# Attention over graphs: the weighing of a group in two pairs of chunks

**Profiler page.** The page is one execution under the profiler, slowest core; times in us unless marked ns, Lnnn a source line. Parts: engine busy times, 40 slices in busy tenths (PEclk is TensorE's granted clock), DMA queues, the critical chain, the costliest instruction groups (busy, mean ns, idle before and its releaser), DMA issues.

```text
span 2571.2 us, 59402 instructions
## 1 busy us (share of the span) xinstructions
PE 2380.3 (93%) x15168; PEld 1689.9 (66%) x15168; DVE 1922.2 (75%) x4968; ACT 1988.1 (77%) x4648; POOL 1564.1 (61%) x2014
## 2 busy tenths in 40 slices
PE   6999999898998989999599999999999999999998
PEld 5666666665666666666366776766767667676775
DVE  5887777686776778777377777777777777777776
ACT  5888878687887878888378877887778777778775
POOL 6233343333343423341289888898888888888886
PEclk9999999998999999999799999999999999999999
DMA  5443434343434344332532434234342344433422
GB/s 150 103 125 106 102 102 128 104 104 104 99 104 125 107 104 128 105 97 75 153 83 73 123 104 129 74 84 123 106 129 73 82 121 112 121 80 82 127 76 62
DMA packets 168918, 269.33 MB, mean 105 GB/s; under 512 B 26192, under 2 KB 78416, under 8 KB 168528
## 3 DMA queue, kind: packets, MB, share of 16 engines
q1 hardware_dynamic: 168528, 264.87, 39.3%
HBM read 88.61 MB, written 25.17 MB: 44 GB/s over the span
## 4 chain that ended last, share of the span: by engine, by line
PE 31%; POOL 10%; issue 5%; ACT 3%; DVE 2%; POOLq 0%; SPq 0%; DVEq 0%; DMA 0%; ACTq 0%
PE m_ps L825 11%; PE t_ps L926 9%; PE o_ps L880 5%; POOL halves L504 5%; PE s_ps L909 4%; POOL halves L499 4%; ACT probs L622 1%; POOL x L481 1%; DVE masked L809 1%; DVE pt L791 1%; PE m_ps L863 0%; ACT ht_hi L548 0%; SPq L376 0%; PE m_ps L836 0%; PE m_ps L841 0%
## 5 line engine op out<-in xcount | busy, mean ns | idle before, releaser
L809 DVE CUSTOM_DVE_ANT_0 masked<-s_ps,bias 128x512 f32<-128x512 f32 x1536 | 1048.7, 686 | 318.5 <-PE s_ps L909 274.6
L622 ACT ACTIVATE probs<-masked,neg_max 128x512 f32<-128x512 f32 x1536 | 1106.7, 721 | 204.9 <-DVE neg_max L809 183.0
L926 PEld LDWEIGHTS t_ps<-ident,probs 128*128 128x128 f32 x6144 | 719.1, 141 | 596.2 <-ACT probs L622 255.6
L926 PE MATMUL t_ps<-ident,probs 128*128 128x128 f32 x6144 | 967.5, 280 | 106.7 <-ACT probs L622 74.8
L610 ACT ACTIVATE pt<-t_ps 128x512 f32<-128x512 f32 x896 | 533.3, 595 | 281.1 <-PE t_ps L926 232.5
L909 PE MATMUL s_ps<-qk_stack 96*128 96x512 f32 x1536 | 671.2, 437 | 41.3 <-issue 24.3
L499 POOL TENSOR_TENSOR halves<-masked 128x256 f32<-128x256 f32 x768 | 547.0, 734 | 133.3 <-DVE neg_max L809 87.4
L504 POOL TENSOR_TENSOR halves<-halves 128x512 f32<-128x512 f32 (+2 forms) x576 | 476.1, 827 | 45.2
L791 DVE COPY pt<-t_ps 128x512 f32<-128x512 f32 x640 | 438.5, 685 | 69.3 <-PE t_ps L926 51.9
L880 PE MATMUL o_ps<-pt,v_sb 128*32 128x512 f32 x3072 | 411.3, 609 | 1.7 <-issue 1.7
L490 POOL TENSOR_TENSOR x<-x,update 128x512 f32<-128x512 f32 x48 | 61.3, 1277 | 561.1 <-DVE update L760 561.1
(11 more groups left out here) (76 smaller groups left out, 2916.4 us busy)
## 6 DMA issues: line engine op xcount, KB each, us to landing
qk_stack<-qk_parts SPq DMA_DIRECT2D x1152, 128.0 KB, 2.4
bias<-in_adj_dram SPq DMA_DIRECT2D x32, 1024.0 KB, 7.6
x_next<-in_x_dram SPq DMA_DIRECT2D x64, 192.0 KB, 3.1
x<-in_x_dram SPq DMA_DIRECT2D x64, 192.0 KB, 2.8
between_dram<-x SPq DMA_DIRECT2D x64, 192.0 KB, 1.9
x_next<-between_dram SPq DMA_DIRECT2D x64, 192.0 KB, 2.5
x<-between_dram SPq DMA_DIRECT2D x64, 192.0 KB, 2.9
out_dram<-x SPq DMA_DIRECT2D x64, 192.0 KB, 2.8
```

Of the source, the lines that this page charges most:

```text
L622: nc.scalar.activation(probs[:, n % 4, :], masked[:, n % 4, :], ACT.Exp, bias=neg_max[:, g.slot(), u, t:t + 1], scale=-1.0, accum_out=sums ...
L809: nc.vector.tensor_tensor_reduce(out=masked[:, n % 4, :], in0=s_ps[:, n % 2, :], in1=bias[:, g.slot(), t, :], scale=negate, scalar=BIG, op ...
L926: last = nc.tensor.transpose(t_ps[:, n % T_BANKS, c * P:(c + 1) * P], probs[:, n % 4, c * P:(c + 1) * P], ident[:])
```

**Old kernel.**

| | before |
|---|---|
| median of 3 runs | 2567.99 us (2564.72 to 2577.13) |
| the profiled execution | 2573.06 us, span 2571.2 us |
| TensorE multiplications busy | 2380.3 us, 93% |
| TensorE weight loads busy | 1689.9 us, 66% |
| ScalarE busy | 1988.1 us, 77% |
| VectorE busy | 1922.2 us, 75% |
| GpSimd busy | 1564.1 us, 61% of the span; 1073.11 us of the 1230 us from 1330 to 2560 us (layer 1) |
| mean granted clock of TensorE | 0.979 |

**Computes.**

```python
h = relu(layernorm(x))
q, k, v = h @ Wq, h @ Wk, h @ Wv              # layer 0 adds biases to all three, layer 1 to v
s = q k^T * scale + bias(adj)                 # 512 x 512 for each head
# layer 0: beta * adj, and -9e15 where adj is 0; layer 1: 2 * adj, rows without a nonzero score dropped
o = softmax(s) @ v
x = x + o                                     # layer 1: x + o @ Wo.T + bo
```

**Modification.** The four bursts of a group stand at lags 19, 21, 23 and 25 before, one at a time. After it, two stand back to back at lag 20 and two at lag 24. In steps of a group of 16 that is 4 and 8 in place of 3, 5, 7 and 9 of the next group's steps. Nothing else differs, the number of instructions included.

```diff
-LAG_WEIGH = (19, 21, 23, 25)
+LAG_WEIGH = (20, 20, 24, 24)
 LAG_COPY, LAG_OUT, LAG_NORM = 26, 29, 31
```

**Forecast.** TensorE, busy for 93% of the span, was taken to bound most steps. 160 pairs saving 24 to 37 us, less some 10 us given back, made -20 us: 2548 us, range 2522 to 2588.

**Outcome.** Slower: a run takes 0.59% more time than it did.

| | before | after |
|---|---|---|
| median of 8 runs each, taken together | 2567.1 us (2564.72 to 2577.13) | 2583.86 us (2581.3 to 2587.67) |
| after over before, as recorded (not the quotient of the two medians) | | 1.0059, 95% interval 1.0044 to 1.0075 |
| the profiled execution, span | 2571.2 us | 2583.6 us |
| TensorE multiplications busy | 2380.3 us | 2365.3 us |
| TensorE waits for probabilities (transposes, L926) | 74.8 us in 122 waits | 102.7 us in 193 waits |

The account below looks back on a forecast made before the run.

Parts of the forecast that it names:

- That joining two bursts saves TensorE time: On TensorE, a single burst costs 1.08 us, an appended one 0.85 to 0.93; a pair saves 0.15 to 0.23 us.
- That 160 of the pairs turn this into 24 to 37 us of time: All pairs but those at step 24, 160 of 192, save the kernel 24 to 37 us.
- That some 10 us are given back, mostly at step 24: Held transposes let ScalarE run dry, and short steps may wait for ScalarE or GpSimd: some 10 us, mostly at step 24.
- That in dense groups two steps of lead between scores and transposes cover most of the hold: In dense groups, the two steps between scores and transposes cover most of the about 2 us a pair holds the transposes.
- The way to the other side that the prediction named: In short steps each pair makes TensorE wait 0.35 us, saves only 0.2: about 2597 us; slower by over 0.5%: 0.22.

**Why the prediction was wrong.**

A burst is the four multiplications of L880 that weigh the values by one chunk of keys, and a pair is two of them back to back. A graph has 48 steps, one for each tile of scores; tile 22 is the one whose scores are made in step 22 and which TensorE transposes two steps later, behind the burst or pair of that step. The change makes six pairs in a graph, at steps 4, 8, 20, 24, 36 and 40.

The prediction was 2548 us, some 20 us faster; the kernel became slower by 0.59%, about 15 us. The main cause of the slowdown is the pair at step 24 of each graph, one of six. Put in by itself, with all other bursts single, it made the kernel slower by a factor of 1.0052 (1.0036 to 1.0068), against 1.0059 for the whole change; with the five other pairs and this one split again, the factor was 0.9998 (0.9989 to 1.0007).

**That joining two bursts saves TensorE time: right, and sized too small.** The prediction read 0.15 to 0.23 us a pair from a burst's rows. Measured on the lengths of the steps, a single burst costs 1.14 us, not 1.08, and a pair 2.00; the appended burst came at 0.86 us, as estimated (0.85 to 0.93). So a join saves 0.28 us, and 192 joins would save 192 x 0.28 = 54 us of TensorE's work.

**That 160 of the pairs turn this into 24 to 37 us of time: the step that failed, and the one that had the sign wrong.** They gave nothing that can be measured (0.9998). The prediction took the dense stretches, where TensorE shows no idle gap, as bound by TensorE, and counted each saving there as time. But a saving counts only up to the next place where another engine sets the pace, and each graph has several. In layer 0 the pair at step 20 saved 0.28 us, and step 27 gave back 0.26, since ScalarE has no idle time to speak of from tile 23 to tile 30; the pairs at steps 36 and 40 saved 0.28 us each, and steps 42 and 44 became 0.30 and 0.46 us longer. In layer 1 steps 3 to 16 did become 6.7 us shorter over the 16 graphs, and steps 16 and 17 became longer by 0.50 us a graph. There the tiles' scores came earlier, but GpSimd's sums over the masked tiles did not: GpSimd was idle for 0.3 of about 5 us in steps 16 to 18 in either trace. VectorE's wait for these sums grew from 0.58 to 1.03 us (median of graphs 2 to 13), and TensorE then waited for the probabilities. VectorE's row in one graph before and after, and TensorE's wait behind it after:

```profile
1775.74 0.29 DVE L782 TENSOR_REDUCE total<-halves 128x4 f32<-128x128 f32 x1 [0.63 <-POOL halves L504]
...
1785.37 0.29 DVE L782 TENSOR_REDUCE total<-halves 128x4 f32<-128x128 f32 x1 [1.03 <-POOL halves L504]
1787.36 0.65 PE L926 MATMUL t_ps<-ident,probs 128*128 128x128 f32 x4 [0.43 <-ACT probs L622]
```

That GpSimd takes savings of layer 1 is read from these traces; no run took work from it.

**That some 10 us are given back, mostly at step 24: the right place, and near the size.** The prediction had the pair at step 24 save nothing and cost most of these 10 us. By itself it cost some 13 us (9.3 to 17.5 by the interval). With nothing saved by the other five, that loss is all that is left. It arises as the prediction said, by ScalarE's copy of a held tile: in steps 23 to 31 ScalarE sets the pace, and what delays its inputs delays the kernel. The transposes of tile 22 stand behind two bursts in place of one. With this pair alone ScalarE's next probabilities start 0.79 us later (0.50 with the whole change, where the pair at step 20 had put TensorE ahead), and the lag is still there, unchanged, eight tiles on. Over 16 graphs that is 12.2 us in layer 0 (7.6 with the whole change).

**That in dense groups two steps of lead between scores and transposes cover most of the hold: not so.** At steps 20, 36 and 40 of layer 0 ScalarE stood idle for 1.43 us in front of a held tile, where it had been 0.57 with single bursts. It had slack there to make up most of it, but the saving of the pair went with it; at step 24 it had no slack.

**What was not on the list at all: TensorE's clock.** In layer 1 an undisturbed graph loses only 0.14 us in steps 16 to 32 to the pair at step 24 alone (28.17 us against 28.03). Most of that layer's 14.1 us come from graphs of about 29.65 us and more: behind steps 28 and 29, in the first of which TensorE waits longer for ScalarE than before (1.21 us in place of 0.99), the granted clock fell to the lower of its two levels, 8 times in that execution against 2 before, and 4 times with the five other pairs. With the whole change a graph of this kind took 30.10 us against 28.65 undisturbed. These counts are from one profiled execution of each kernel. The granted clock of whole executions points the same way: on average 0.9755 in the 8 with the change, 0.9763 in the 4 with this pair alone, and 0.9776 in the 11 with the five others, against 0.9780 in 28 of the kernel before. The Trainium skill's page "Perfetto Trace Analysis", section "Matmul Optimizations", says that TensorE scales its power by utilization and that multiplications should run back to back in batches. The trace agrees in part: the clock fell behind a stretch with 1.39 us of work in 3.50 (granted 0.51), but in another graph it stayed at 1.00 behind 1.40 in 3.50. And here batching two bursts made the steps beside them emptier: before, that stretch held 1.63 us of work.

**The way to the other side that the prediction named** was 0.35 us of waiting in the short steps for every pair, 2597 us. The direction came true by another split: no net cost from five of the six pairs, and nearly all of it from the sixth.

The Trainium skill's page "Perfetto Trace Analysis", section "Identifying the Most-Contended Engine", warns that TensorE's busy share is no good measure of how near it is to its limit. No run here measures that distance. What this case shows is that a high busy share did not make TensorE's work the kernel's time: TensorE is 93% busy before, gets 15.0 us less busy time from the change (2380.3 to 2365.3), and the kernel takes longer.

Still open: what moved in the loop's ends, where the sums of single traces differ by up to 8 us either way. With the pair at step 24 alone the two layers' steps 16 to 32 grew by 26 us together and the execution by 14.3, so how much of the loss belongs to each layer is not settled. Also open is why exchanging ScalarE's copies and probabilities, tried as a test, cost 1.7% with the single bursts too. Moving both pairs to steps 19 and 23 was slower still (1.0096, 1.0066 to 1.0126), with the same lag of ScalarE in layer 0.

**What to carry to other kernels.**

Before joining bursts of work on a busy engine, look at the engines that it feeds, at the very step where the joined burst will stand: where one of them has had no idle time for several steps and has none after, it cannot make up what its next input comes later, and the loss returns in every repetition (here 0.79 us, unchanged eight tiles on). A saving on the busiest engine is worth its size only where no other engine sets the pace between it and the end of the repetition; look for such places before multiplying by the number of repetitions. And test a pattern that repeats at several places one place at a time: here one place of six held nearly the whole loss.

**What the runs showed of the hardware.**

- Four multiplications of 128x32 by 128x512 (each in two rows), one for each head, cost 1.14 us between other work and 0.86 us (2.00 - 1.14) behind four of the same kind: entering and leaving such a burst cost TensorE 0.28 us here.
- The granted clock fell to its lower level, 1.2 GHz (0.51 granted in the stretch read), behind a stretch in which TensorE had waited 1.21 and 0.89 us for ScalarE, and in another graph it did not fall behind the same waits (1.00 granted). A fall cost about 1.45 us of the graph (30.10 us against 28.65); a multiplication for the scores took 0.78 us at the lower level and 0.48 at the upper.
- Which of two instructions ScalarE takes first in each step, the probabilities or the copy, made 41 us of 2572 with the same work and single bursts; why is open.
